# Causal mask of each unit's first segment: from an accumulating matmul on TensorE to the step on VectorE that takes the row maximum

## What was changed

For the first segment of each unit, TensorE no longer adds the mask. VectorE takes the maximum of the blocks left of the diagonal (unmasked ones) into `left_max`, and then one `tensor_tensor_reduce` adds the fp32 mask to the 128x128 diagonal block in place in PSUM and takes the maximum of it and `left_max`. That maximum isn't negated, so the bias is formed with a negated scale (`neg_scale`, one more small VectorE instruction in the weight preparation). Second segments keep the mask matmul and the single reduction. GpSimd makes the fp32 mask (one more memset, and one more `affine_select` behind the fourteenth split). If the unit's first segment has only one block, which happens in none of the units, no left maximum would be taken.

```diff
+        mask_32 = sb("mask_32", [P, P])
...
+        left_max = sb("left_max", [P, S_BUFS])
+        neg_scale = sb("neg_scale", [P, 1])
...
+            seq.mark(nc.gpsimd.memset(mask_32[:], 0.0))
...
+                if k == 13:
+                    nc.gpsimd.affine_select(out=mask_32[:], in_=mask_32[:], compare_op=ALU.is_ge, fill=MASKED,
                                             base=0, pattern=[[-1, P]], channel_multiplier=1).then_inc(consts, 1)
...
+                seq.mark(nc.vector.tensor_scalar(neg_scale[:], amax[:, 4:5], -float(C) ** -0.5 / (XS * XS), None, ALU.mult))
...
                 dve.wait_ge(s_done, k + 1)
                 wait(dve, exp_done, k + 1 - S_BUFS)
-                for s, (b, i, first) in enumerate(segments(UNITS[k])):
-                    seq.mark(nc.vector.tensor_reduce(nmax[:, k % S_BUFS, s:s + 1], scores_of(k, first, i + 1),
+                row = k % S_BUFS
+                b, i, first = segments(UNITS[k])[0]
+                if i > 0:
+                    seq.mark(nc.vector.tensor_reduce(left_max[:, row:row + 1], scores_of(k, 0, i), axis=AXX, op=ALU.max))
+                for b, i_right, first in segments(UNITS[k])[1:]:
+                    seq.mark(nc.vector.tensor_reduce(nmax[:, row, 1:2], scores_of(k, first, i_right + 1),
                                                      axis=AXX, op=ALU.max, negate=True))
+                seq.settle(n - 1)
+                diagonal = scores_of(k, i, 1)
+                seq.mark(nc.vector.tensor_tensor_reduce(out=diagonal, in0=diagonal, in1=mask_32[:], scale=1.0,
+                                                        scalar=left_max[:, row:row + 1], op0=ALU.add, op1=ALU.max,
+                                                        accum_out=nmax[:, row, 0:1]))
                 seq.settle()
                 for s in range(n):
-                    last = nc.vector.tensor_scalar(nbias[:, k % S_BUFS, s:s + 1], nmax[:, k % S_BUFS, s:s + 1], amax[:, 8:9], math.log(ES),
-                                                   ALU.mult, ALU.add)
+                    last = nc.vector.tensor_scalar(nbias[:, row, s:s + 1], nmax[:, row, s:s + 1], (neg_scale[:], amax[:, 8:9])[s],
+                                                   math.log(ES), ALU.mult, ALU.add)
                 last.then_inc(nb_done, 1)
...
+                    if k == 0:
+                        dve.wait_ge(consts, 7)
                     row_max(k)
...
-                            mm(to, qT_lo[:, query], xT_hi[:, keys], start=False, stop=hi < end, skip_group_check=True)
-                    last = mm(scores_of(k, first + i, 1), ident_bf[:], mask_bf[:], start=False, stop=True, skip_group_check=True)
+                            last = mm(to, qT_lo[:, query], xT_hi[:, keys], start=False, stop=hi < end or first == 0, skip_group_check=True)
+                    if first > 0:
+                        last = mm(scores_of(k, first + i, 1), ident_bf[:], mask_bf[:], start=False, stop=True, skip_group_check=True)
                 last.then_inc(s_done, 1)
```

More of the change, by code:

```diff
@@ L411, in _ @@
                     nc.gpsimd.affine_select(out=ident_h[:], in_=ident_h[:], compare_op=ALU.not_equal, fill=1.0,
+                                            base=0, pattern=[[-1, P]], channel_multiplier=1).then_inc(consts, 1)
+                if k == 13:
+                    nc.gpsimd.affine_select(out=mask_32[:], in_=mask_32[:], compare_op=ALU.is_ge, fill=MASKED,
                                             base=0, pattern=[[-1, P]], channel_multiplier=1).then_inc(consts, 1)
```

## What the kernel has to compute

```python
xn = _layernorm(x, axis=-1)
# attention
xa = jnp.einsum('btc,dc->btd', x, Wm_attn)
xa = (xa - mean) * jax.lax.rsqrt(var + EPS) * bn_gamma + bn_beta
q, k, v = jnp.split(xa, 3, axis=-1)
att = jnp.einsum('btc,bsc->bts', q, k) * scale
causal = jnp.tril(jnp.ones((Tt, Tt), dtype=bool))
att = jnp.where(causal[None, :, :], att, -jnp.inf)
att = jax.nn.softmax(att, axis=-1)
y = jnp.einsum('bts,bsc->btc', att, v)
...
x = x + _L0_attn_ref(xn, ...) + _L0_ffn_ref(xn, ...)
```

## Baseline

| | |
|---|---|
| median of 3 runs | 135.98 us (135.89 to 136.25) |
| the profiled execution, its own time | 136.15 us |
| span of its trace | 134.4 us |
| TensorE matmul (PE), busy | 122.3 us, 91% of the span |
| TensorE weight load (PEld), busy | 98.4 us, 73% |
| VectorE (DVE), busy | 109.1 us, 81% |
| ScalarE (ACT), busy | 110.9 us, 83% |
| GpSimd (POOL), busy | 108.3 us, 81% |
| TensorE's mean granted clock | 0.998 of full |
| chain that ended last | PE 63%, POOL 12%, DVE 10%, issue 5%, ACT 4%, DMA 3% |

### Its profile

The page is one execution under the profiler, slowest core; times in us unless marked ns, Lnnn a source line. Parts: engine busy times, 40 slices in busy tenths (PEclk is TensorE's granted clock), DMA queues, the critical chain, the costliest instruction groups (busy, mean ns, idle before and its releaser), DMA issues.

```text
span 134.4 us, 3844 instructions
## 1 busy us (share of the span) xinstructions
PE 122.3 (91%) x1377; PEld 98.4 (73%) x1377; DVE 109.1 (81%) x370; ACT 110.9 (83%) x182; POOL 108.3 (81%) x104
## 2 busy tenths in 40 slices
PE   5978878999885899999999999999999999999980
PEld 5967666778475687777768877886787877888970
DVE  0698999999694779998997696895995998797970
ACT  4069899999995789999959989999979979999700
POOL 4188559999999999999998999887989989888000
PEclk9999999999999999999999999999999999999999
DMA  4999003579997599999999998999999999999955
GB/s 129 251 308 312 0 0 63 98 138 178 142 194 139 113 135 225 182 136 215 184 148 205 190 124 163 190 123 196 193 154 121 259 184 202 195 155 191 248 151 157
DMA packets 76386, 22.47 MB, mean 167 GB/s; under 512 B 67856, under 2 KB 76048, under 8 KB 76368
## 3 DMA queue, kind: packets, MB, share of 16 engines
q1 hardware_dynamic: 75616, 21.71, 91.1%
q10 hardware_dynamic: 752, 0.52, 1.4%
HBM read 3.35 MB, written 2.10 MB: 41 GB/s over the span
## 4 chain that ended last, share of the span: by engine, by line
PE 63%; POOL 12%; DVE 10%; issue 5%; ACT 4%; DMA 3%; POOLq 0%; ACTq 0%
PE banks L1045 6%; PE banks L1035 6%; PE banks L1009 6%; PE banks L1011 6%; PE banks L1010 6%; PE banks L1036 6%; PE banks L928 4%; PE banks L933 4%; PE banks L929 4%; POOL e_split L358 3%; DMA x_sb<-x_dram 3%; DVE ln_st L611 3%; PE banks L877 2%; PE banks L878 2%; POOL ln_r L328 2%
## 5 line engine op out<-in xcount | busy, mean ns | idle before, releaser
L358 POOL TENSOR_TENSOR e_split<-e,e_split 128x1024 f16<-128x1024 f32 x33 | 70.0, 2133 | 6.0 <-ACT e L537 5.6
L755 DVE TENSOR_REDUCE nmax<-banks 128x1 f32<-128x1024 f32 (+7 forms) x32 | 22.9, 750 | 7.9 <-PE banks L1012 7.9
L537 ACT ACTIVATE e_split<-banks,nbias,amax 128x1024 f16<-128x1024 f32 (+7 forms) x32 | 25.4, 842 | 4.6 <-DVE nbias L759 4.4
L537 ACT ACTIVATE e<-banks,nbias,amax 128x1024 f32<-128x1024 f32 (+7 forms) x32 | 25.5, 849 | 0.0
L638 DVE BATCH_NORM_STATS2 fst<-e 128x6 f32<-128x512 f32 x32 | 20.4, 679 | 1.8 <-ACT e L451 1.8
L1035 PE MATMUL banks<-u_hi,eT 128*128 128x129 f16 x144 | 19.6, 220 | 0.0
L1036 PE MATMUL banks<-u_lo,eT 128*128 128x128 f16 x144 | 19.6, 219 | 0.0
L451 ACT ACTIVATE e<-banks 128x512 f32<-128x512 f32 x32 | 17.3, 596 | 0.7 <-PE banks L878 0.7
L459 ACT ACTIVATE e_split<-e 128x1024 f16<-128x1024 f32 x16 | 17.0, 1061 | 0.4
L928 PE MATMUL banks<-w_hi,eT 128*128 128x128 f16 x112 | 15.5, 219 | 1.0 <-DVE x_sb L650 1.0
L1010 PE MATMUL banks<-xT_lo,qT_hi 128*128 128x512 f16 (+3 forms) x48 | 15.6, 326 | 0.0
(11 more groups left out here) (169 smaller groups left out, 308.5 us busy)
## 6 DMA issues: line engine op xcount, KB each, us to landing
x_sb<-x_dram SPq DMA_DIRECT2D x4, 256.0 KB, 4.8
x_sb<-x_dram SPq DMA_DIRECT2D x2, 512.0 KB, 7.1
eT<-e_split SPq DMA_TRANSPOSE x64, 3.3
out_dram<-x_sb SPq DMA_DIRECT2D x4, 256.0 KB, 3.3
w_sb<-w_dram SPq DMA_DIRECT2D x1, 775.0 KB, 7.9
out_dram<-x_sb SPq DMA_DIRECT2D x1, 512.0 KB, 3.5
w_sb<-w_dram SPq DMA_DIRECT2D x1, 256.0 KB, 5.5
out_dram<-x_sb ACTq DMA_DIRECT2D x1, 256.0 KB, 3.0
```

What stands on the lines that cost most here:

```text
L358: nc.gpsimd.tensor_tensor(e_split[:, buf, 1, 0:width(k)], e32[:, buf, 0:width(k)], e_split[:, buf, 0, 0:width(k)], ALU.subtract).then_inc( ...
L537: last = nc.scalar.activation(to[:, P * first:P * (first + i + 1)], scores_of(a, first, i + 1), ACT.Exp, bias=nbias[:, a % S_BUFS, s:s + 1 ...
L755: seq.mark(nc.vector.tensor_reduce(nmax[:, k % S_BUFS, s:s + 1], scores_of(k, first, i + 1), axis=AXX, op=ALU.max, negate=True))
```

## On the chip

New time over old: 1.0073, so slower.

The changed kernel takes 137.01 us (median of 22 runs) against 136.00 us for the kernel before, timed beside it. The ratio is 1.0073, with a 95% interval of 1.0054 to 1.0091: slower by 0.7%, where 135.5 us was forecast. A ratio is taken from the fast runs of both kernels and a median from all runs, so that a ratio is not quite the quotient of two medians.

The account below looks back on a forecast made before the run. TensorE was taken to set the pace, ScalarE close behind and setting the end. TensorE's -0.66 us and VectorE's +0.15 us by then put the end about 0.5 us earlier: 135.5 us, range 134.9 to 136.4.

Parts of the forecast that it names:

- TensorE sets the pace and can be 1.05 us earlier: From 67.5 to 120 us TensorE has no idle time; removing 19 masks at 0.055 us saves at most 1.05 us.
- VectorE gains 0.07 us in each unit of two segments and 0.2 us in each of one, 2.1 us together: Work added to VectorE's row maxima: 13 units at +0.07 us, six at +0.2 us, about 2.1 us together.
- Of VectorE's work only what lies in saturated stretches counts: Of VectorE's about 2.1 us of added work, only the part inside saturated stretches is on the path.
- The end is set by ScalarE, which runs without a break from 109.08 us: ScalarE's last stretch and tail come about 0.5 us earlier: TensorE's 12 masks -0.66 us, VectorE's two maxima +0.15 us.
- GpSimd's extra select lands where nothing waits for it: The additional select on GpSimd was claimed to land where nothing waits for it closely; no size was given.
- The other side as named: PSUM step 0.3 us longer in every unit, late biases delay exponentials: 136.6 us; slower by over 0.3% had chance 0.22.

## Review

### Why the prediction was wrong

**The forecast** was 135.5 us, 0.5 us faster; the kernel takes 137.01 us against 136.00, slower by 0.73% (0.54 to 0.91%). The measured outcome has two causes, of about equal size, each shown by a kernel with that part alone. VectorE's step is longer than what it replaced: alone, with TensorE's masks kept, it made the kernel 0.53% slower (0.35 to 0.70%). And taking 19 masks out of TensorE's stream saved no time at all and cost some: alone it made the kernel 0.31% slower (0.13 to 0.50%), because the DMA fetch of TensorE's next 16 KB of instructions moved from 119.7 to about 121 us, where it held up the transposes that the last units wait for: the one of the fourteenth unit's low half took 5.0 to 5.2 us from issue to landing instead of 4.2. With 19 one-column matmuls put into idle places of TensorE's first 15 us, the whole change came down from 1.0073 to 1.0040 and TensorE's part alone from 1.0031 to 0.9998: about 0.33% belongs to the fetch, 0.40% is left for VectorE.

**"TensorE sets the pace and can be 1.05 us earlier": the work was right, its worth wrong.** TensorE's busy time fell from 122.3 to 121.0 us. But a full engine is not the only limit. In the kernel before the transposed low half of the fourteenth unit came just as TensorE was ready for it; the changed kernel waited 1.31 us there, and the kernel with only the 19 masks left out 1.87 us, which is more than the saving.

**"VectorE gains 0.07 us in each unit of two segments and 0.2 us in each of one, 2.1 us together": too small by half.** Measured from the first maximum to VectorE's next job it is 0.18 and 0.33 us, an estimate of 13 x 0.18 + 6 x 0.33 = 4.3 us from one unit of each kind; VectorE's busy time rose by 3.7 us. The prediction took the 286 ns of the same operation elsewhere in the kernel. In the change it took 352 ns, and it brings a second instruction, an accumulator read (141 ns), that the bias must wait for. The trace of the kernel before showed that read beside the operation all the same, 82 ns each:

```profile
L696 DVE DVE_READ_ACCUMULATOR2_ANT bn<- x3: 81/82/83, 33.7 to 34.1; 128x1 f32 x3
```

The Trainium skill, in "VectorE: DVE Perf Modes", section "Two Vector instructions with no wait between them", states that an operation which also writes out its accumulator is two instructions, the main one and an accumulator read. By that, the trace agrees: 19 steps, 19 reads. It would have told the missing term; the size comes from the trace.

**"Of VectorE's work only what lies in saturated stretches counts": right, but the way it reaches TensorE was left out.** The prediction looked for it at ScalarE alone. The scores of a unit wait until an older unit's exponentials have freed their pair of banks, and where query and value projections take a pair of the ring, that is the unit two back and not three. There the kernel before had little room: one unit's exponentials ended at 82.85 us and the scores that wait for them began at 82.98. With VectorE's step longer TensorE waits for exponentials three times, 1.0 us together; with VectorE's step changed and the masks kept three times, 0.7 us; before, never.

**"The end is set by ScalarE, which runs without a break from 109.08 us": this step failed.** After the change that stretch began at 109.13 us and its last copies started at 124.56 us (124.62 before), and yet TensorE's last group of matmuls started 0.67 us later, at 130.75 instead of 130.08 us. Counted from ScalarE's table load ahead of the first exponential, which came 0.68 us earlier in the changed kernel's trace, ScalarE's last copies came 0.6 us later, which is VectorE's share, and TensorE's last group 1.3 us later: there too ScalarE explains half at most. What the end followed was the DMA queue: in ten of eleven traces TensorE's last group began 7.5 to 7.8 us behind the landing of the fourteenth unit's low half. The transposes there are issued one behind the other, in the kernel before five from 114.19 to 119.71 us, 1.38 us apart, two for each unit; a unit of TensorE takes about 2.75 us. TensorE, ScalarE and this queue run at the same pace, and the prediction had counted two of them.

**"GpSimd's extra select lands where nothing waits for it": held.** It took 0.30 us at 65.43 us, and neither VectorE nor ScalarE waited for GpSimd behind it by more than before. The first bias came 3.19 us behind ScalarE's table load, against 2.86 before, which is the 0.33 us of VectorE's step in the first unit; with only the 19 masks left out it came after 2.87 us.

**The other side as named**, a step 0.3 us longer in every unit and 136.6 us, was half of it. VectorE's step alone, with the masks kept, gave 136.65 us, with about 0.18 us in most units. What was not named at all is the fetch.

**What stays open:** how far the fetch and VectorE's lateness overlap at the end. With only the 13 units of two segments changed the low half landed before the fetch, and the kernel was still 0.48% slower (0.27 to 0.69%), with TensorE waiting 0.57 us for ScalarE in its place. The kernels with and without 19 extra matmuls in idle places have intervals that overlap. When the extra matmuls were put into the warm-up instead, in place of four of its own, the kernel with only the masks left out came to 1.0051 (1.0018 to 1.0083), not below the 1.0031 without them; why isn't known. Nor does the time of the fetch alone give the end: in those two kernels with extra matmuls it came 51.2 and 51.0 us behind ScalarE's table load, and their ends lie 0.7 us apart. And each kernel has one trace. In that of the kernel before the stretch up to the table load took 0.4 to 0.7 us longer than in all the others but one, and where that comes from isn't known.

### What to carry to other kernels

Before a saving on the busiest engine is counted, look at what that engine will wait for next once it is earlier: rows that show "just in time" (a wait of 0.2 us for a DMA, a bank freed 0.13 us ahead of its use) are limits of their own, and several at one pace cap the gain at nothing. Cost an operation with an accumulator as two instructions plus what waits for the second, and take a product that is moved from TensorE's pipeline (0.055 us) to VectorE (0.18 to 0.33 us) as an exchange at a bad rate. When a kernel lives on DMA transposes, the number of instructions in a stream is itself a variable: a change of 0.3% may be the phase of a fetch, and a few idle instructions in a place where the engine waits anyway help to tell.

### What the runs showed of the hardware

- A fetch of 16 KB of instructions stops the DMA transposes for one to two microseconds. In the changed kernel the transposes' queue moved 250 packets in the microsecond of the fetch, 29 in the next, and 1,069 in the one after that. There are 11 such fetches, 9 to 14 us apart. The delay is partly caught up: transposes land about 0.9 us apart right behind it and 1.4 us apart otherwise, so a fetch hurts most just ahead of a landing that somebody waits for.
- The Trainium skill, "Runtime: NRT & Kernel Launch", section "Instruction fetch mechanics", says that an engine's instructions are refilled in blocks of 16 KiB, 256 instructions, over a DMA queue of its own, and calls the cost of crossing such a boundary mostly hidden. The size agrees: one packet of 0.02 MB on q8 each time, and a stream shorter by 38 instructions moved the fetch by 1.6 us (1.3 us with only the masks left out). Hidden it was for TensorE's own stream, which shows no idle time at the fetches at 109.9 and 119.7 us in the kernel before, but not for the transposes beside it; here the measurement decides.
- The same VectorE instruction on a 128x128 PSUM block took 286 ns with its output in SBUF and 352 ns with its output written back to the block in PSUM, and its accumulator read took 82 and 141 ns. The two also differ in their arithmetic (multiply, then a sum from zero; add, then a maximum from a value of each row), and no run shows which of the differences costs the time.
- Fewer and longer matmuls in the warm-up did not keep the clock: with two of 512 columns instead of ten of 128 ahead of them, TensorE's mean granted clock was 0.85 of full from 6 to 10 us and 0.72 from 10 to 14 us, so that it stood at 1.2 GHz for a part of the first layer-norm products and not at 2.4 GHz throughout.
